# A stricter gate on the choice gathers, and other banks and another order for the late shared chunk

**Profile.** One profiled execution on the slowest core, in us unless ns is written; L12 is line 12 of the kernel. 1 busy time (PEld: TensorE's weight loads), 2 busy tenths in 40 slices (PEclk: granted clock), 3 DMA queues, 4 the chain that ended last, 5 costly groups with the idle time before them and its releaser, 6 DMA issues.

```text
span 388.1 us, 6306 instructions
## 1 busy us (share of the span) xinstructions
PE 362.8 (93%) x1961; PEld 312.8 (81%) x1961; DVE 227.1 (59%) x556; ACT 143.5 (37%) x292; POOL 177.7 (46%) x162
## 2 busy tenths in 40 slices
PE   2998899999999999999999989989999999999991
PEld 2877789888788888888878768769999999999871
DVE  6787556359822121222248896875766566566696
ACT  1652457234454343333334716533222322222110
POOL 0605665477063536423332116863443444177782
PEclk9979999999999999999999999999999999999997
DMA  6995255145962133310111067753433434255633
GB/s 213 371 326 157 87 164 193 58 141 200 367 253 75 78 137 135 110 34 35 41 41 42 3 197 153 187 167 87 120 110 112 128 107 115 86 166 162 187 99 122
DMA packets 26949, 53.98 MB, mean 139 GB/s; under 512 B 4278, under 2 KB 16054, under 8 KB 26582
## 3 DMA queue, kind: packets, MB, share of 16 engines
q1 hardware_dynamic: 21686, 39.28, 30.6%
q0 software_dynamic: 5232, 14.29, 13.3%
HBM read 40.19 MB, written 15.47 MB: 143 GB/s over the span
## 4 chain that ended last, share of the span: by engine, by line
PE 73%; DVE 10%; DMA 5%; POOL 4%; issue 4%; ACT 2%; SPq 1%; POOLq 0%; DVEq 0%; ACTq 0%
PE gu L1552 10%; PE y L1944 10%; PE gu L1554 10%; PE gu L1553 10%; PE gu L1916 4%; PE gu L1920 4%; PE gu L1917 4%; PE y L1552 3%; PE y L1553 2%; PE y L1554 2%; PE gu L1578 2%; DMA xgT_f<-y_k,slot_s 2%; PE gu L1928 2%; PE gu L1865 1%; PE y L1658 1%
## 5 line engine op out<-in xcount | busy, mean ns | idle before, releaser
L616 POOL TENSOR_TENSOR w_lo<-w_raw,w_hi 128x768 fp32r<-128x768 f32 (+3 forms) x26 | 34.4, 1345 | 76.4 <-ACT w_hi L750 59.1
L1552 PE MATMUL gu<-act_hi,w_hi 128*128 128x512 f32 x132 | 54.3, 412 | 1.5 <-DVE hid L1053 1.5
L1053 DVE TENSOR_TENSOR hid<-silu,gu 128x512 f32<-128x512 f32 x24 | 16.5, 686 | 64.6 <-PE gu L1554 64.4
L1553 PE MATMUL gu<-act_lo,w_hi 128*128 128x512 f32 x132 | 52.5, 397 | 0.0
L1554 PE MATMUL gu<-act_hi,w_lo 128*128 128x512 f32 x124 | 49.5, 399 | 0.0
L978 ACT ACTIVATE silu<-gu 128x176 f32<-128x176 f32 x47 | 14.9, 317 | 72.0 <-PE gu L1920 72.0
L1916 PE MATMUL gu<-w_hi,xgT 128*128 x94 | 38.6, 412 | 0.6 <-ACT xgT L933 0.6
L1434 DVE TENSOR_TENSOR hid<-silu,gu 128x176 f32<-128x176 f32 x47 | 15.8, 337 | 37.3 <-ACT silu L978 34.7
L779 ACT ACTIVATE hid_hi<-hid 128x512 fp32r<-128x512 f32 x24 | 15.2, 632 | 49.1 <-DVE hid L1053 49.0
L1552 PEld LDWEIGHTS gu<-act_hi,w_hi 128*128 128x128 f32 x132 | 25.2, 191 | 7.2 <-DVE hid L1053 1.9
L1917 PE MATMUL gu<-w_lo,xgT 128*128 x94 | 30.1, 322 | 0.0
(11 more groups left out here) (346 smaller groups left out, 910.3 us busy)
## 6 DMA issues: line engine op xcount, KB each, us to landing
y_k<-w_raw SPq DMA_DIRECT2D x47, 128.0 KB, 2.0
w_raw<-in_w_gu SPq DMA_DIRECT2D x16, 352.0 KB, 4.5
w_raw<-in_wc SPq DMA_DIRECT2D x8, 576.0 KB, 3.9
w_hi_f<-in_w0s SPq DMA_DIRECT2D x6, 368.0 KB, 4.8
y_k<-hid SPq DMA_DIRECT2D x1, 2048.0 KB, 12.5
w_dn<-in_w_dn SPq DMA_DIRECT2D x1, 1936.0 KB
w_raw<-in_ws SPq DMA_DIRECT2D x5, 384.0 KB, 3.0
w_hi_f<-y_k SPq DMA_DIRECT2D x6, 256.0 KB, 4.2
```

What stands on the lines that cost most here:

```text
L616: nc.gpsimd.tensor_tensor(w_lo[par][:, w], w_raw[par][:, w], w_hi[par][:, w].bitcast(F32), ALU.subtract).then_inc(split, 1)
L1053: V.tensor_tensor(out[rows(tail)], silu[s][rows(tail)], up[rows(tail)], ALU.mult).then_inc(s_prod, 1)
L1552: T.matmul(out, w[0], x[0], start=start, stop=False)
L1553: T.matmul(out, w[0], x[1], start=False, stop=False)
```

**Old kernel.**

| | before |
|---|---|
| median of three runs | 389.17 us (388.51 to 392.58) |
| profiled execution | 389.89 us |
| its span | 388.1 us |
| TensorE busy | 362.8 us (93%) |
| VectorE busy | 227.1 us (59%) |
| ScalarE busy | 143.5 us (37%) |
| GpSimd busy | 177.7 us (46%) |
| TensorE in the chain that ended last | 73% |
| granted TensorE clock, mean | 0.984 |

**Reference program.**

```python
N, E, K, I_MOE, I_SH = 1024, 16, 4, 176, 704
logits = h @ router_w.T
top_vals, top_idx = jax.lax.top_k(softmax(logits), K)
top_vals = top_vals / top_vals.sum(-1, keepdims=True)
comb = zeros((N, E)).at[arange(N)[:, None], top_idx].add(top_vals)
y = einsum('eni,eih->enh', silu(h @ w_gate[e]) * (h @ w_up[e]), w_down)
routed = einsum('enh,ne->nh', y, comb)
shared = silu(h @ sh_gate) * (h @ sh_up) @ sh_down
return routed + sigmoid(h @ sh_gate_w) * shared     # x + this
```

**Modification.** Four edits. The gate of choice gather n goes from 32 + n // 2 finished outputs to 33 + n, at most 47. Gate and up of the second half of the tokens go to banks `Y[0][1]` and `Y[1][1]` instead of `GU[0][0]` and `GU[1][0]`, and wait for 46 outputs instead of for the two tail products. The down products run half 0 tail, half 0 full, half 1 tail, half 1 full instead of both tails and then both full chunks; the second half's wait for all products. The shared adds of the first half of the tokens wait for its own down products alone.

```diff
-Y_OPEN, Y_A_TILE = 32, 2
+Y_OPEN = 33
@@
-        late_ps = [[GU[0][1], GU[1][1]], [GU[0][0], GU[1][0]], [GU[0][0]] * 2, [GU[1][0]] * 2]
+        late_ps = [[GU[0][1], GU[1][1]], [Y[0][1], Y[1][1]], [GU[0][0]] * 2, [GU[1][0]] * 2]
@@ choice_rows(k, t), n = k * NT + t
-                pool.wait_ge(t_put, min(SLOT_TILES, Y_OPEN + n // Y_A_TILE))
+                pool.wait_ge(t_put, min(SLOT_TILES, Y_OPEN + n))
@@ add_shared(t)
-                dve.wait_ge(s_d, 2 * (c + NC[SH]) - 1 + s)
+                dve.wait_ge(s_d, 2 * (c + NC[SH] - 1 + s))
@@ late_gate_up(s)
                 if s:
-                    pe.wait_ge(s_prod, 2 * (c + NA) + 2)
+                    pe.wait_ge(t_put, SLOT_TILES - 1)
@@ late_down(q, s, tail)
-                pe.wait_ge(s_prod, 2 * (c + NA) + LATE.index(u) + 1)
+                pe.wait_ge(s_prod, 2 * (c + NA) + LATE.index(s if s else u) + 1)
@@
             for s in range(2):
                 late_down(NA + 1, s, True)
-            for s in range(2):
                 late_down(NA, s, False)
```

**Effect.** Slower: a run takes 1.7% more time than it did.

| | before | after |
|---|---|---|
| median | 390.07 us (387.72 to 392.58, 10 runs) | 396.38 us (395.84 to 399.15, 10 runs) |
| ratio after to before | | 1.0173, 95% interval 1.0135 to 1.021 |
| profiled execution | 389.89 us | 397.9 us |
| its span | 388.1 us | 396.1 us |
| 47th output copied out | 365.07 us | 365.33 us |

A forecast was written before the change was run, and what follows sets the result against it. GpSimd's queue of choice gathers was taken to bound the end: the last starts 10.8 us later, giving 400.0 us with a 6.72 us landing or 396.2 with 2.9. Between them it predicted 398.2 us, range 395.4 to 401.2.

The forecast's parts named there:

- The queue of gathers sets the end, and the new gate moves it: End of kernel: 32 choice gathers on GpSimd bound it; the new gate starts the last at 387.6 us, 10.8 later.
- The late shared chunk's banks, wait and order give nothing: Beside the gather queue: TensorE's down products end at 380.30, before the last gather lands at 383.55; given nothing.
- Fewer gathers beside the tiles don't quicken them: Tile loop: paced by TensorE, and nothing suggests that fewer gathers beside it quicken it.
- The last landing, from start to data in place, takes between 2.9 and 6.72 us: Last gather at the kernel's end: 6.72 us gives 400.0 us, 2.9 gives 396.2; something between expected, 398.2 us.
- The rival, by which it would not have been slower: Gathers after the tiles follow at 0.95 us, saving 6.3 us over 21 intervals: 389.9 us with short landing; within 1% 0.04.
- the forecast's figure for a short landing: Kernel end: if VectorE has caught up, the last gather takes 2.9 us, 3.8 comes off, total 396.2 us.

**Why the prediction was right in the main, and where it missed.**

The main cause of the loss is the gate on the choice gathers. Asking for 33 + n finished outputs, not 32 + n // 2, ties one gather to one tile of 2.27 us, where GpSimd issues one per 1.25 us by itself. A queue that had run beside the tiles was pushed behind them: gather 10 of 32 started at 361.6 us instead of 349.8, close to the last tile output at 365.3. With the gate alone the part of the kernel behind the last tile output took 30.7 us, with the whole change 30.8 us, before 23.0 us.

- **The queue of gathers sets the end, and the new gate moves it.** Borne out. The last gather was forecast for 387.6 us, 10.8 us later; it started at 388.80, 12.0 us later. 0.3 us came with the tile loop's later end, some 0.9 us from gathers whose issue took 1.0 to 1.2 us while VectorE was adding. The forecast put 1.25 us for each of 21 intervals, though it had itself read 1.30 us for the last seventeen of the kernel before; 1.30 is what they took.
- **The late shared chunk's banks, wait and order give nothing.** Borne out: alone they made a ratio of 0.997 (0.993 to 1.001), and 22.96 us behind the last output against 23.03.
- **Fewer gathers beside the tiles don't quicken them.** Borne out: the 47th output came at 365.33 us, before at 365.07, and the 0.3 us between them already stood at the output before the first gather (336.78 against 336.51).
- **The last landing, from start to data in place, takes between 2.9 and 6.72 us, since VectorE has four shared adds to do just then.** This is the step that missed. The landing took 2.78 us, so all 3.9 us came off. The shared adds read one input from PSUM and don't hold GpSimd. With the backlog of 17 choice adds reading a PSUM tile in place of the gathered rows, the last issue took 0.95 us; with those adds reading SBUF 4.44 us, with 8 of their 256 columns added 0.95 us.
- **The rival, by which it would not have been slower: GpSimd closes the gap of 0.30 us behind the tiles.** It didn't: 0.30 us stands before nearly every gather to the end.

So the new gate cost 12.0 us at the start of the last gather and took 3.9 us off its landing, 3.5 of them a stall in its issue that the old gate had run into; the other 0.45 us came behind the issue and have no shown cause. That offset isn't a reward for waiting: with a gate of 32 + 2n/3 the stall fell on gather 29 (3.26 us) in place of the last, and the kernel was slower by 0.45% (0.1% to 0.8%).

That the median of 396.38 us fell next to 396.2, the forecast's figure for a short landing, is partly luck. That figure started from the median of three runs, 389.17 us, and ten gave 390.07; and its last gather started 1.2 us too early. The profiled pair agrees in mechanism and not with that number: 12.0 us less 3.9 us is 8.0 us, as the spans have it, and the medians differ by 6.3 us.

The Trainium skill, on its page SBUF — State Buffer, section "SBUF: two separate sides", describes a port pair that VectorE and GpSimd share by an exclusive lock, taken also by a VectorE operation with two SBUF inputs (against a GpSimd operation that reads SBUF). The comparison of adds from SBUF and from PSUM agrees with it (4.44 against 0.95 us); the gather reads its row numbers, `slot_s`, from SBUF. There the lock is held for one whole instruction by whichever of the two starts first. The trace is less simple: the issue at 376.83 us lasted through the ends of ten adds, while those at 374.03 and 375.28 us passed within 0.95 and 1.25 us. The same page, in "A bandwidth-pool intuition that's wrong (but worth ruling out)", has a measured DMA of GpSimd's beside a VectorE copy as blocked until about 115 ns behind the end of VectorE's operation. Here the whole issue ended 0.80 to 0.83 us behind the last such add, in three kernels; at what moment within that the wait ended, no row shows.

The profiles fit more tightly than the medians: the kernel before took 387.87 us at a mean granted clock of 0.997 of full speed and 392.52 us at 0.981. The 7.7 us behind the tiles lie within the interval of the ratio, 1.35% to 2.1% of 390 us, which is 5.3 to 8.2 us. Why the medians moved by 6.3 us and the fastest runs by 8.1 is not explained.

What stays open: why the stream of adds let the gathers at its start through (before, those issued at 374.03 and 375.28 took 0.95 and 1.25 us within it) and held the one at 376.83; and why gathers 0 and 8, the first of a choice, came 0.75 us behind the output that let them go and not 0.3. Neither was tried. For the same reason the stall's cause rests a little on place: the gather that passed among the adds reading PSUM came 2.9 us into their stream, the one held among the adds from SBUF 3.2 us. Not tried either were the late chunk's edits in a kernel without the stall, where VectorE waited 1.54 us for TensorE's down products.

**What to carry to other kernels.**

A gate that paces side work by the steps of a loop is priced at its last steps: count which step the tenth, twentieth and last item wait for, and how many items are left behind the loop at their own pace. Here 22 of 32 gathers, at 1.30 us each, were still to come when the 43rd of 47 outputs was ready. And where GpSimd issues transfers near the end, look at what VectorE reads at that time: a backlog of operations with two SBUF inputs added 2.3 to 3.5 us to one issue here, a backlog that read one input from PSUM did not.

**What the runs showed of the hardware.**

- An indirect gather of 128 rows of 1 KB held GpSimd for 0.95 us and left 0.30 us before the next, whether tiles ran beside it or not; beside VectorE's adds from SBUF single issues took 1.0 to 1.25 us. The median landing of a kernel's gathers was 2.8 to 3.0 us from the start.
- The same issue took 3.26 to 4.44 us inside a gapless stream of VectorE adds with both inputs in SBUF and ended 0.80, 0.81 and 0.83 us after the last of them (the kernel before, with the late chunk's edits alone, with the gate of 32 + 2n/3). In the third VectorE was idle behind that add, in the other two it went on with adds that read one input from PSUM.
- Those adds cost VectorE the same either way: 17 in 6.75 us from PSUM, 0.40 us each, and 0.40 us from one to the next from SBUF.
